# The first layer of a graph network, rewritten: products on a sum in PSUM, one scan for a chunk, layouts turned on ScalarE

## The diff under test

The sum of the six terms, the factors of an edge (the scalar, the vector, the matrix from the five numbers) and the list of indices for the one-hots lie in PSUM. Each product then reads one operand from SBUF and one from PSUM, and each addition works on the sum in PSUM with one operand in SBUF. ScalarE writes the factors, turns the finished sum from edge order into feature order in SBUF, writes a mask of the same order, and turns the scanned rows back before they are stored. VectorE runs one scan of 1,792 elements, one chunk later, in place of 32 scans of 56. The table's columns are reordered so that the 32 that are multiplied by the scalar lie together. The hidden numbers of eight edge tiles come from one matmul with 80 rows and a block-diagonal weight, 7 matmuls a chunk in place of 56. The comparison of keys stays as it was. `row_used` releases a buffer of gathered rows when the products are made, where the store of the messages did so before.

```diff
-for col, k in ((0, 0), (8, 2)):
+for col, k in ((0, 0), (32, 2)):
...
-for col, k in ((16, 1), (40, 3), (64, 4), (88, 5)):
+for col, k in ((8, 1), (40, 3), (64, 4), (88, 5)):
...
+STACK = 8
+TILES = CH // STACK
+HALVES = ((0, 4), (4, 3))
...
+scalar_sum = sb("scalar_sum", [P, CH, M])
+def term(flat):
+    return flat.rearrange("p (t o k) -> p t o k", o=M, k=3)
+terms = [term(sb(f"term{k}", [P, CH * 24])[:]) for k in range(2)]
+zf = sb("zf_l0", [P, D, CH])
+mask = sb("mask_l0", [P, D, CH])
+same0 = sb("same0_l0", [P, 1])
+msg = sb("msg_l0", [P, CH, D])
...
+wd = sb("wd", [STACK * 10, STACK * 16])
+emb_s = [sb(f"emb_s{b}", [STACK * 10, TILES * P]) for b in range(2)]
+hid = sb("hid", [P, CH, 16])
+acc = st.enter_context(nc.psum_tensor("acc_l0", [P, 4 * 512], F32))
+p_h = st.enter_context(nc.psum_tensor("p_h", [P, 512], F32))
+p_bm = st.enter_context(nc.psum_tensor("p_bm", [P, 512], F32))
 p_cnt = st.enter_context(nc.psum_tensor("p_cnt", [P, 512], F32))
...
+acc_edge = acc[:, 0:CH * D].rearrange("p (t f) -> p t f", f=D)
+bm = p_bm[:, 0:9 * CH].rearrange("p (t n) -> p t n", n=9)
+s_p = p_sv[:, 0:CH]
+v_p = p_sv[:, CH:4 * CH].rearrange("p (t k) -> p t k", k=3)
+iota_p = p_sv[:, 4 * CH:4 * CH + P]
...
-sp.wait_ge(stored[b], at(stored[b], 16 * (i + 1)))
+sp.wait_ge(row_used, c + 1)
...
+def scan(link, c):
+    v.wait_ge(turned_l0, c + 1)
+    v.wait_ge(mask_l0, c + 1)
+    link(V.scalar_tensor_tensor(zf[:, :, 0], tail[:, 0:D], same0[:], zf[:, :, 0], ALU.mult, ALU.add))
+    flat = zf[:].rearrange("p f t -> p (f t)")
+    link(V.tensor_tensor_scan(flat, mask[:].rearrange("p f t -> p (f t)"), flat, 0.0, ALU.mult, ALU.add))
+    V.tensor_copy(tail[:, 0:D], zf[:, :, CH - 1]).then_inc(summed_l0, 1)
+def products(link, c, b, times):
+    g = rows[b]
+    w3, w4, w5 = (g[:, :, k:k + 24].rearrange("p t (o k) -> p t o k", k=3) for k in (40, 64, 88))
+    v_k = v_p.rearrange("p t (a k) -> p t a k", a=1).to_broadcast([P, CH, M, 3])
+    v.wait_ge(gathered[b], 16 * CH * (times + 1))
+    scalars, vectors = acc_edge[:, :, 0:M], acc_edge[:, :, M:D].rearrange("p t (o k) -> p t o k", k=3)
+    def add(what, op=ALU.add):
+        link(V.tensor_tensor(vectors, vectors, what, op))
+    link(V.tensor_tensor(terms[0], w3, v_k, ALU.mult))
+    link(V.tensor_reduce(scalar_sum[:], terms[0], AX.X, ALU.add))
+    link(V.tensor_tensor(terms[0], g[:, :, 32:40].rearrange("p t (o a) -> p t o a", a=1).to_broadcast([P, CH, M, 3]), v_k, ALU.mult))
+    link(V.tensor_tensor(acc_edge, g[:, :, 0:D], s_p.rearrange("p (t a) -> p t a", a=1).to_broadcast([P, CH, D]), ALU.mult))
+    link(V.tensor_tensor(scalars, scalars, scalar_sum[:], ALU.add))
+    add(terms[0])
+    for j in range(3):
+        link(V.tensor_tensor(terms[(j + 1) % 2], w5[:, :, :, j:j + 1].to_broadcast([P, CH, M, 3]),
+                             bm[:, :, 3 * j:3 * j + 3].rearrange("p t (a k) -> p t a k", a=1).to_broadcast([P, CH, M, 3]),
+                             ALU.mult))
+        add(terms[(j + 1) % 2])
+    for sign, op in enumerate((ALU.add, ALU.subtract)):
+        for k in range(3):
+            ahead, behind = (k + 1) % 3, (k + 2) % 3
+            of_v, of_w = (behind, ahead) if sign else (ahead, behind)
+            last = V.tensor_tensor(terms[sign][:, :, :, k], w4[:, :, :, of_w],
+                                   v_p[:, :, of_v:of_v + 1].to_broadcast([P, CH, M]), ALU.mult)
+        link(last)
+        add(terms[sign], op)
+    v.sem_inc(acc_made, 1)
+    v.sem_inc(row_used, 1)
+    v.sem_inc(prep_free, 1)
+def one_chunk(c, b, times, first=False):
+    link, count = chain(v, s_v, start + c * LINKS)
+    y = a5[b]
+    v.wait_ge(prep_made, c + 1)
+    link(V.scalar_tensor_tensor(bm[:, :, 0:9:8], y[:, :, 2:3].to_broadcast([P, CH, 2]), -B, ends_y[:], ALU.mult, ALU.add))
+    for u in range(SUBS):
+        v.wait_ge(counted, 1 + c * SUBS + u)
+        for buf, half, m in ((lo1[u], lo_f, P), (hi1[u], hi_f, NJ)):
+            last = V.tensor_tensor(
+                buf[:], iota_p[:, 0:m].rearrange("p (a n) -> p a n", a=1).to_broadcast([P, CS, m]),
+                half[:, bass.ds(c * CH + u * CS, CS)].rearrange("p (t a) -> p t a", a=1).to_broadcast([P, CS, m]), ALU.is_equal)
+        last.then_inc(one_hot, 1)
+    link(count_shift(link, 2 * c + 1))
+    link(count_shift(link, 2 * c + 2))
+    if not first:
+        scan(link, c - 1)
+    else:
+        link(V.memset(mask[:, :, 0], 0.0))
+        link(V.memset(same0[:], 0.0))
+    link(V.tensor_tensor(squares[:], a3[b][:], a3[b][:], ALU.mult))
+    V.tensor_reduce(length[:], squares[:], AX.X, ALU.add).then_inc(len_made, 1)
+    v.wait_ge(len_root, c + 1)
+    link(V.reciprocal(length[:], length[:]))
+    link(V.tensor_tensor(direction[b][:].rearrange("p k t -> p t k"), a3[b][:],
+                         length[:].rearrange("p (t a) -> p t a", a=1).to_broadcast([P, CH, 3]), ALU.mult))
+    products(link, c, b, times)
+    while count[0] < LINKS:
+        v.sem_inc(s_v, 1)
+        count[0] += 1
+    assert count[0] == LINKS, count
+V.tensor_copy(iota_p, iota_f[:]).then_inc(s_v, 1)
...
+def one_chunk(c, b, times):
+    pe.wait_ge(h_in[b], 16 * STACK * (times + 1))
+    for u, (g0, m) in enumerate(HALVES):
+        pe.wait_ge(h_free, 2 * c + u + 1)
+        for g in range(m):
+            last = nc.tensor.matmul(p_h[:, g * P:(g + 1) * P], emb_s[b][:, (g0 + g) * P:(g0 + g + 1) * P], wd[:],
+                                    start=True, stop=True)
+        last.then_inc(h_made, 1)
...
+def prepare_products(c, b, times):
+    act.wait_ge(loaded[b], at(loaded[b], 64 * (times + 1)))
+    act.wait_ge(prep_free, c + 1)
+    y = a5[b]
+    A_.activation(s_p, s0[b][:], ACT.Copy)
+    A_.activation(v_p, a3[b][:], ACT.Copy)
+    A_.activation(bm[:, :, 2:7:4], y[:, :, 0:1].to_broadcast([P, CH, 2]), ACT.Copy, scale=A)
+    A_.activation(bm[:, :, 1:4:2], y[:, :, 1:2].to_broadcast([P, CH, 2]), ACT.Copy, scale=A)
+    A_.activation(bm[:, :, 5:8:2], y[:, :, 3:4].to_broadcast([P, CH, 2]), ACT.Copy, scale=A)
+    A_.activation(bm[:, :, 4], y[:, :, 2], ACT.Copy, scale=2 * B)
+    A_.activation(ends_y[:, :, 0], y[:, :, 4], ACT.Copy, scale=-A)
+    A_.activation(ends_y[:, :, 1], y[:, :, 4], ACT.Copy, scale=A).then_inc(prep_made, 1)
+def messages(c, first=False):
+    act.wait_ge(summed_l0, c + 1)
+    if not first:
+        act.wait_ge(msg_out, 16 * c)
+    A_.activation(msg[:], zf[:].rearrange("p f t -> p t f"), ACT.Copy).then_inc(s_act, 1)
+    act.wait_ge(s_act, at(s_act, c + 1))
+    act.dma_start(z[:, bass.ds(c * CH, CH), :], msg[:]).then_inc(msg_out, 16)
+def one_chunk(c, b, times, first=False, second=False, after=None):
+    act.wait_ge(h_out, 16 * (c + 1))
+    hid_tiles = hid[:].rearrange("p (j g) k -> p g j k", g=TILES)
+    for u, (g0, m) in enumerate(HALVES):
+        act.wait_ge(h_made, 2 * c + u + 5)
+        for j in range(2):
+            half = slice(j * STACK // 2, (j + 1) * STACK // 2)
+            last = A_.activation(hid_tiles[:, g0:g0 + m, half, :],
+                                 p_h[:, 0:m * P].rearrange("p (g j k) -> p g j k", j=STACK, k=16)[:, :, half, :], ACT.Relu)
+        last.then_inc(h_free, 1)
+    act.wait_ge(h_free, 2 * c + 3)
+    act.dma_start(hidden[:, bass.ds(c * CH, CH), :], hid[:]).then_inc(h_out, 16)
+    act.wait_ge(len_made, c + 1)
+    A_.activation(length[:], length[:], ACT.Sqrt).then_inc(len_root, 1)
+    if not first:
+        messages(c - 1, first=second)
+    line = same[:, bass.ds(c * CH + 1, CH - 1)].rearrange("p (f t) -> p f t", f=1).to_broadcast([P, D, CH - 1])
+    A_.activation(mask[:, :, 1:CH], line, ACT.Copy)
+    A_.activation(same0[:], same[:, bass.ds(c * CH, 1)], ACT.Copy).then_inc(mask_l0, 1)
+    if after is not None:
+        prepare_products(c + 1, *after)
+    else:
+        act.wait_ge(prep_free, c + 2)
+    act.dma_start(unit[:, bass.ds(c, 1)].rearrange("p c k t -> p (c k) t"), direction[b][:]).then_inc(unit_out[b], 16)
+    act.wait_ge(acc_made, c + 1)
+    A_.activation(zf[:], acc_edge.rearrange("p t f -> p f t"), ACT.Copy).then_inc(turned_l0, 1)
```

More of the change, by code:

```diff
@@ L705, in l0_pass @@
             CS = CH // SUBS
-            assert CS * SUBS == CH
+            STACK = 8
+            TILES = CH // STACK
+            HALVES = ((0, 4), (4, 3))
+            assert CS * SUBS == CH and STACK * TILES == CH and STACK * 10 <= P and sum(n for _, n in HALVES) == TILES
             gathered = gather_signals("l0")
@@ L727, in l0_pass @@
                 zero_b = sb("zero_b", [P, P], BF16)
-                lo1 = [sb(f"lo1_{b}", [P, CS, P], BF16) for b in range(2)]
-                hi1 = [sb(f"hi1_{b}", [P, CS, NJ], BF16) for b in range(2)]
+                lo1 = [sb(f"lo1_{b}", [P, CS, P], BF16) for b in range(SUBS)]
+                hi1 = [sb(f"hi1_{b}", [P, CS, NJ], BF16) for b in range(SUBS)]
                 cnt = sb("cnt", [P, NJ])
                 cum = sb("cum", [P, 4, NJ])
-                w1_s = sb("w1_s", [10, 16])
-                emb_s = [sb(f"emb_s{b}", [10, CS * P]) for b in range(2)]
```

(167 more changed lines are left out.)

19 lines of the change are left out of this document (3 added, 16 removed).

## The program it belongs to

```python
def _L0_gnn_ref(node_irreps, edge_index, sh0, sh1, sh2, W):    # M = 8
    src = node_irreps[edge_index[0]]
    feats = {0: src[:, :M][:, :, None], 1: src[:, M:].reshape(E, M, 3)}
    sh = {0: sh0, 1: sh1, 2: sh2}
    msg = {0: zeros((E, M, 1)), 1: zeros((E, M, 3))}
    for idx, (le, ln, lo) in enumerate([(0, 0, 0), (0, 1, 1), (1, 0, 1), (1, 1, 0), (1, 1, 1), (2, 1, 1)]):
        base = jnp.einsum('ijk,ei,emj->emk', CG[le, ln, lo], sh[le], feats[ln])
        msg[lo] = msg[lo] + jnp.einsum('io,eik->eok', W[idx], base)
    tgt = edge_index[1]
    agg0 = jax.ops.segment_sum(msg[0].reshape(E, M), tgt, num_segments=N)
    agg1 = jax.ops.segment_sum(msg[1].reshape(E, 3 * M), tgt, num_segments=N)
    return jnp.concatenate([agg0, agg1], axis=1)
...
# third layer, of the edges alone:
n = edge_vec / jnp.linalg.norm(edge_vec, axis=1, keepdims=True)
h = 2.0 ** 0.5 * jax.nn.relu(emb @ W1 / 10.0 ** 0.5)           # emb: E x 10, W1: 10 x 16
...
x = _layernorm(x + _L0_gnn_ref(x, edge_index, edge_weight1, edge_attr_3, edge_attr_5, W))
x = _layernorm(x + _L1_gnn_ref(...))
x = _layernorm(x + _L2_gnn_ref(...))
x = _layernorm(x + _L3_gnn_ref(x, edge_index))
```

## Where the time went without the edit

| | before |
|---|---|
| median of 3 runs | 14551.98 us (14551.18 to 14558.74) |
| the profiled execution | 14556.59 us, span of its trace 14554.7 us |
| busy over the span, TensorE, VectorE, ScalarE, GpSimd | 7429.1, 5539.7, 1908.6, 7777.7 us |
| first layer's gathers (1,568) | busy 1990.6 us, idle before them 508.7 us |
| adjacency scatters (1,568) | busy 1542.5 us, idle before them 555.6 us |
| mean load of the DMA engines from 1000 to 2000 us | 46% |

### Profiler output for the unedited kernel

The page is one execution under the profiler, slowest core; times in us unless marked ns, Lnnn a source line. Parts: engine busy times, 40 slices in busy tenths (PEclk is TensorE's granted clock), DMA queues, the critical chain, the costliest instruction groups (busy, mean ns, idle before and its releaser), DMA issues. The chain is left out here.

```text
span 14554.7 us, 124157 instructions
## 1 busy us (share of the span) xinstructions
PE 7429.1 (51%) x45884; PEld 5049.7 (35%) x45884; DVE 5539.7 (38%) x8377; ACT 1908.6 (13%) x2218; POOL 7777.7 (53%) x7345
## 2 busy tenths in 40 slices
PE   3333333000000599989998000000099999999598
PEld 2333333000000244444444000000077777777444
DVE  5666666300000101010101233333188888888601
ACT  0000000000000000000000111211134444444100
POOL 4777777677777411111110777776665555554320
PEclk6555555555555799989998555555599999999799
DMA  3444444000000587868784211111111111111186
GB/s 136 154 154 154 152 148 148 19 0 0 0 0 0 178 293 269 294 218 294 267 296 171 42 39 39 39 42 33 24 27 31 37 31 31 32 36 29 41 300 246
DMA packets 514129, 1617.62 MB, mean 111 GB/s; under 512 B 232892, under 2 KB 314996, under 8 KB 422484
## 3 DMA queue, kind: packets, MB, share of 16 engines
q1 hardware_dynamic: 257652, 1346.32, 26.0%
q0 software_dynamic: 234368, 154.18, 6.2%
q10 hardware_dynamic: 21600, 110.00, 1.9%
HBM read 1262.50 MB, written 352.41 MB: 111 GB/s over the span
## 5 line engine op out<-in xcount | busy, mean ns | idle before, releaser
L197 POOL DMA_INDIRECT z_l<-table,idx_l x1568 | 1689.1, 1077 | 1309.8 <-DMA dir_p<-unit 815.1
L197 POOL DMA_INDIRECT g_l<-table_l,idx_l x1568 | 1990.6, 1269 | 508.7 <-issue 501.5
L1857 PE MATMUL p_r<-prod_k,ident 128*128 128x128 f32 x12544 | 1755.6, 284 | 183.3 <-DVE prod_k L2117 179.4
L818 POOL DMA_INDIRECT adj<-worth,sq x1568 | 1542.5, 984 | 555.6 <-issue 510.3
L197 POOL DMA_INDIRECT g_gat<-table,idx_gat x1568 | 1479.6, 944 | 514.1 <-issue 499.6
L1857 PEld LDWEIGHTS p_r<-prod_k,ident 128*128 128x128 f32 x12544 | 1609.2, 196 | 254.6 <-DVE prod_k L2117 221.4
L959 PE MATMUL p_h<-w_s,emb_s 10*128 10x16 f32 x3136 | 678.6, 370 | 1520.1 <-ACT hid L985 1233.8
L959 PEld LDWEIGHTS p_h<-w_s,emb_s 10*128 10x128 f32 x3136 | 672.8, 328 | 1528.9 <-ACT hid L985 1236.7
L363 PE MATMUL pc_l<-spread,cross_lo 128*128 128x448 f32 x28 | 25.2, 1019 | 2235.1 <-DVE spread L367 2071.3
L1493 PE MATMUL pr<-diag,ones 128*128 128x256 f32 x2 | 1.2, 715 | 2110.6 <-DVE diag L1511 2110.6
L2117 DVE TENSOR_TENSOR prod_k<-p_t,h_l 128x512 f32<-128x512 f32 x1568 | 1067.5, 681 | 0.0
(11 more groups left out here) (515 smaller groups left out, 13190.3 us busy)
## 6 DMA issues: line engine op xcount, KB each, us to landing
adj<-zeros SPq DMA_DIRECT2D x28, 7056.0 KB, 25.4
cells_cheb0a<-adj SPq DMA_DIRECT2D x140, 1344.0 KB
cells_cheb0b<-adj SPq DMA_DIRECT2D x140, 1344.0 KB
cells_cheb1a<-adj SPq DMA_DIRECT2D x140, 1344.0 KB
cells_cheb1b<-adj SPq DMA_DIRECT2D x140, 1344.0 KB
cells_l<-adj SPq DMA_DIRECT2D x140, 1344.0 KB
gat_rows<-prod_gat ACTq DMA_DIRECT2D x28, 952.0 KB, 3.8
start_rows<-zeros SPq DMA_DIRECT2D x28, 896.0 KB, 4.2
```

The costliest lines, as they stand in the source:

```text
L197: return pool.indirect_dma_start(out=dest, out_offset=None, in_=table_ap, in_offset=bass.IndirectOffsetOnAxis(ap=index, axis=0))
L818: pool.indirect_dma_start(out=adj, out_offset=bass.IndirectOffsetOnAxis(ap=cell[:, t:t + 1], axis=0), in_=worth_u[:, t:t + 1], in_offset=N ...
L1857: last = nc.tensor.matmul(p_r[:], ident[:], prod_k[q % 2][:, :, :, k].rearrange("p g t w -> p (g t) w"), start=(k == 0), stop=(k == 15))
```

## Measured

Faster: a run takes 2.4% less time than it did.

The changed kernel takes 14203.89 us (8 runs, 14197.64 to 14212.74) against 14555.30 us for the kernel before in runs beside it: a ratio of 0.9759, 95% interval 0.9748 to 0.9769, 351 us less. The spans of the two profiled executions, 14554.7 and 14203.4 us, differ by the same 351 us.

A forecast was written before the change was run, and what follows sets the result against it. The prediction took GpSimd's gathers to set the first layer's pace. 319 us of stretch and about 7 us behind the last gather gave 14552 - 326, about 14230 us, range 14170 to 14310.

The forecast's parts named there:

- The gathers set the pace.: First layer: GpSimd's gathers follow each other with no wait but issue, 1272 ns of work and 0.30 us of issue each.
- Products and one-hots lose their stretch, 11 us a chunk.: First layer, one operand in PSUM: 16 gathers at 0.35 us and some eight losing about 0.65 are no longer stretched.
- The long scan still costs a gather about 3 us in place of 4.9.: First layer's scan, message and mask still in SBUF: 3.89 us against 7.36, so a gather loses about 3 us.
- The comparison keeps 3 us, small operations take 1.: First layer, stretch left per chunk: 3 us beside the unchanged key comparison, 1 us put to small operations.
- Stretch falls from 18.4 to about 7 us a chunk.: First layer's 56 gathers a chunk, time above 0.94 us each: 11.4 us a chunk less, 28 chunks, 319 us.
- The tail is worth 7 us, the later layers keep their time.: Behind the last gather the scan moves beside the scatters, about 7 us more gained; later layers unchanged.
- Hand-overs might make a chunk longer, 95 us in place of 89.: Slower case: hand-overs between VectorE, ScalarE and TensorE lengthen a first-layer chunk, giving about 14720 us; chance of slower 0.03.

## Review

### Why the prediction was right

The main cause of the 351 us: in the first layer GpSimd's gathers set the pace, and VectorE's operations that read two operands from SBUF stretched them; with one operand in PSUM the mean gather fell from 1269 to 1053 ns, 340.0 us over 1,568 gathers. With the sum and the factors of the products put back into SBUF, at an unchanged VectorE busy time, the gathers took 168.8 us longer again; with the one-hots' index list put back, 105.5 us. These two make 274 of the 340 us, if they add up; they were not undone together.

- *The gathers set the pace.* Right. With 392 us more of VectorE work on operands in PSUM the kernel took 14235 us, 31 us more, half of which is a longer tail behind the last gather. The shorter VectorE work by itself is worth little, because VectorE waits some 22 us of each chunk for rows, and already waited 19 us before.
- *Products and one-hots lose their stretch, 11 us a chunk.* Right: none is left in the trace. Undone one at a time the parts are worth 168.8 / 28 = 6.0 and 105.5 / 28 = 3.8 us a chunk. The one-hots are worth less than the 5.2 us that the forecast gave them (eight gathers at 0.65). Counted over the whole trace of the run with their list put back, their gathers do lose 4.5 us a chunk, but those beside the comparison of keys, which follows at once, lose 0.7 us less than in the changed kernel, because the first of them starts later in the operation that holds it up.
- *The long scan still costs a gather about 3 us in place of 4.9.* Right: 3.87 us against 0.94, which is 2.93. With its second operand in PSUM the kernel went on to 14117 us, the gathers 79.1 us shorter. The 32 old scans held a gather for 5.81 us; the difference to 3.87, some 2 us a chunk or 54 us in all, goes with the shorter time of the one scan (3.89 against 7.36 us). This part was read from the rows and not undone by itself. Whether the real mask can be kept in PSUM was not tried.
- *The comparison keeps 3 us, small operations take 1.* The comparison took 3.2 us a chunk, the small ones nothing that the rows show.
- *Stretch falls from 18.4 to about 7 us a chunk.* The forecast's parts of the old stretch (11, 4.9, 3 and 1) add up to 19.9 and not to 18.4. Counted over all gathers of the old trace they were 5.5 us beside the products, 4.9 beside the one-hots, 4.8 beside the scans, 2.6 beside the comparison and 0.4 beside small operations, 18.2 in all. 6.1 us were left, so 12.1 us a chunk or 340 us were won where 11.4 us and 319 were forecast.
- *The tail is worth 7 us, the later layers keep their time.* Tail and scatters together gave 5.8 us. The third layer came out some 7 us shorter, and why is open. Against these stands a first gather that starts 2.5 us later (153.9 against 151.4 us). So the time fell by 351 us and not by 326: 21 us from the gathers and most of the rest from the third layer, which was forecast to keep its time.
- *Hand-overs might make a chunk longer, 95 us in place of 89.* They did not: a chunk takes 76.8 us. The wait for ScalarE's factors is 65.5 us in all on VectorE, which still waits 612 us for rows. The new table columns, the earlier release of a row buffer and the eightfold fewer hidden matmuls were not undone alone, but GpSimd's idle time before its gathers is 511.2 us against 508.7, so none of them shortened a wait of the engine that sets the pace.

The Trainium skill, "SBUF — State Buffer", section "Who interferes with whom", says that VectorE and GpSimd share a port pair, and that an operation of VectorE with two SBUF inputs contends with a GpSimd instruction that reads SBUF, while one with at most one SBUF input, outside the modes that use both ports, does not. The traces agree: a gather, which reads its list of indices from SBUF, takes 0.94 us beside the scan with an operand in PSUM and 3.87 us beside the same scan with both in SBUF. In the same section the page infers that `tensor_tensor` does not hold up GpSimd's writing of DMA descriptors. That does not carry over to these indirect gathers: moving one input of `tensor_tensor` into SBUF made them 105.5 and 168.8 us longer. Whether the reading of the indices or the writing of descriptors waits, no run here tells.

### What to carry to other kernels

Where a gather issued by GpSimd sets the pace, look at its duration by what VectorE does beside it: the smallest duration is the floor (0.94 us here), and what lies above it came in this layer almost wholly from VectorE's operations on two SBUF operands and could be won without touching the gather. One operand in PSUM was enough, at no cost to VectorE's own time (2.01 us against 2.03 for the one-hots); ScalarE, with time to spare, can put it there. Read such a change by the slow instruction's mean, not by VectorE's busy time: 193 us less VectorE work went with 351 us won, and 392 us more cost only some 31.

### What was not expected of the hardware

A gather that starts while VectorE runs an operation on two SBUF operands does not just run slower: it ends at a fixed time behind that operation. Counted over the changed kernel's trace, all 139 such gathers end 0.75 to 0.82 us after the operation, even where another of its kind follows at once, and of the other 1,429 none but the first takes over 1.05 us, nearly all 0.94. So the price is the time that the operation still has to run when the gather starts: 2.39 us for a gather that met 1.57 us of an operation of 1.84 us, and 1.46 us, with the one-hots' list back in SBUF, for one that met 0.65 us of the same operation. The 32 short scans of the kernel before, 0.23 us apart, acted like one long operation: the gather of 5.81 us ended 0.8 us after the last of them.
